# Pass three of a graph network: y transposed by VectorE, rows in node order, edges tile by tile, bias means on ScalarE

**Trace summary.** One profiled execution on the slowest core, in us unless ns is written; L12 is line 12 of the kernel. 1 busy time (PEld: TensorE's weight loads), 2 busy tenths in 40 slices (PEclk: granted clock), 3 DMA queues, 4 the chain that ended last, 5 costly groups with the idle time before them and its releaser, 6 DMA issues. The chain is left out here.

```text
span 1687.3 us, 44787 instructions
## 1 busy us (share of the span) xinstructions
PE 1539.3 (91%) x10714; PEld 1373.0 (81%) x10714; DVE 1277.8 (76%) x3977; ACT 1069.3 (63%) x2654; POOL 1162.4 (69%) x1600
## 2 busy tenths in 40 slices
PE   1699999999959999999469999999999999999996
PEld 1588888888738888888469999999999999999985
DVE  2699999999828888889436767777777777777765
ACT  0477777777727777777425666666666666666655
POOL 5588888888278888882287666666676666666421
PEclk9899999999969999999789999999999999999998
DMA  2599999999848999999554555555555555555431
GB/s 75 132 299 297 304 306 304 308 294 318 278 148 274 295 301 300 293 301 288 156 126 113 138 133 142 139 137 134 134 138 139 137 137 135 133 137 139 124 106 50
DMA packets 435212, 330.90 MB, mean 196 GB/s; under 512 B 147024, under 2 KB 350354, under 8 KB 435122
## 3 DMA queue, kind: packets, MB, share of 16 engines
q1 hardware_dynamic: 370658, 212.78, 44.2%
q10 hardware_dynamic: 45648, 78.54, 13.5%
q0 software_dynamic: 18816, 38.57, 9.1%
HBM read 188.25 MB, written 141.46 MB: 195 GB/s over the span
## 5 line engine op out<-in xcount | busy, mean ns | idle before, releaser
L981 POOL TENSOR_TENSOR node_in<-node_in,b2b_bc 128x512 f32<-128x512 f32 x98 | 128.6, 1312 | 220.2 <-PE banks L1012 220.1
L392 POOL DMA_INDIRECT erows<-x_tab,src_now x196 | 215.2, 1098 | 45.8 <-issue 35.1
L532 ACT ACTIVATE std<-mv,eps 128x4 f32<-128x4 f32 x196 | 58.1, 296 | 288.4 <-DVE mv L523 279.8
L392 POOL DMA_INDIRECT erows<-in_x_dram,src_now x196 | 206.0, 1051 | 48.6 <-issue 41.9
L392 POOL DMA_INDIRECT erows<-y_tab,src_now x196 | 202.2, 1032 | 46.5 <-issue 44.6
L356 ACT ACTIVATE part<-banks,omu_mean 128x128 f32<-128x128 f32 x392 | 122.6, 364 | 105.7 <-PE banks L326 82.0
L1151 DVE TENSOR_TENSOR aggT_lo<-banks,aggT_hi 128x512 fp32r<-128x512 f32 x98 | 67.8, 692 | 148.6 <-ACT aggT_hi L1096 148.6
L552 ACT ACTIVATE done<-val,nmr,rstd 128x128 f32<-128x128 f32 x392 | 161.1, 491 | 0.0
L1065 PE MATMUL banks<-w2b,node_hid 128*128 128x128 f32 x784 | 151.2, 274 | 1.0 <-DVE val L1147 1.0
L1066 PE MATMUL banks<-w2b,node_hid 128*128 128x128 f32 x784 | 151.6, 275 | 0.0
L368 DVE SCALAR_TENSOR_TENSOR mess_rows<-banks,u_mean,part 128x128 f32<-128x128 f32 x392 | 118.5, 344 | 41.7 <-ACT part L356 34.7
(11 more groups left out here) (192 smaller groups left out, 5084.8 us busy)
## 6 DMA issues: line engine op xcount, KB each, us to landing
window_rows<-messages SPq DMA_DIRECT2D x588, 64.0 KB
node_in<-in_x_dram SPq DMA_DIRECT2D x98, 256.0 KB
z_tab<-done SPq DMA_DIRECT2D x98, 256.0 KB
x_tab<-val ACTq DMA_DIRECT2D x98, 256.0 KB
node_in<-z_tab ACTq DMA_DIRECT2D x98, 256.0 KB
y_tab<-done ACTq DMA_DIRECT2D x98, 256.0 KB
node_in<-y_tab SPq DMA_DIRECT2D x98, 256.0 KB, 3.0
out_dram<-done SPq DMA_DIRECT2D x98, 256.0 KB, 2.3
```

The costliest lines, as they stand in the source:

```text
L392: pool.indirect_dma_start(erows[:, g.slot(8), v, :], None, table, IndirectOffsetOnAxis(ap=src_now[:, g.slot(8), v:v + 1], axis=0), bounds_ ...
L981: pool.tensor_tensor(node_in[:, n.slot(8), :, :], node_in[:, n.slot(8), :, :], b2b_bc[:, :].unsqueeze(1).to_broadcast([P, U, D]), ALU.add) ...
```

**Starting point.**

| what | value |
| --- | --- |
| time, median of 3 runs | 1686.54 us |
| the profiled execution: its time, its span | 1689.1 us, 1687.3 us |
| busy share of the span: PE, PEld, DVE, ACT, POOL | 91%, 81%, 76%, 63%, 69% |
| pass three, 1150 to 1600 us (450 us, 55 groups): busy PE | 450.00 us |
| the same stretch: busy PEld, DVE, ACT, POOL | 422.37, 323.47, 284.91, 305.37 us |
| the same stretch: granted clock, DMA share, GB/s | 1.00, 0.51, 137 |
| VectorE's transpose of the attributes, 128x256 (L1119) | 435 ns |
| ScalarE, 128x128 out of PSUM with a scale (L356) | 364 ns |
| GpSimd: `b1b_mean` 128x256 (L970), `edgeT_hi` cast (L972) | 624 ns, 400 ns |
| issue of one attribute load, four dimensions (L930), median | 589 ns |
| issue of the output store, three dimensions (L481), median | 406 ns |
| issue of one window load, two dimensions (L449), median | 333 ns |

**Computes.**

```python
h = concat([y[src], edge_attr], 1)                      # 25000 x 256
h = relu(h @ W1a + b1a) @ W1b + b1b                     # messages, 25000 x 128
agg = segment_sum(h, dst) / max(count, 1)               # mean by destination
h2 = concat([y, agg, u[batch]], 1)                      # batch is 0 everywhere
out = layernorm(y + relu(h2 @ W2a + b2a) @ W2b + b2b)
```

**Modification.**

`y_tab` has its rows in node order and is read with `src_all`-like indices; edges and nodes lie tile by tile (edge v*128+p on partition p) instead of two or four successive rows a partition. The transposed y no longer comes from TensorE: y is loaded a second time as 32x32 blocks by four more loads from SyncE, and VectorE transposes them into bank 3. The attribute loads have three dimensions instead of four. The bias means and the high part of the attributes go from GpSimd to ScalarE. `rows_of_y` is gone.

```diff
-        y_tab = nc.dram_tensor("y_tab", (NODE_GROUPS * NODES, D), F32).ap()
+        y_tab = nc.dram_tensor("y_tab", (N, D), F32).ap()
+        y_blocks = x1T
+        def store_message_tiles(sp, g, out_rows, buffer, s_ms, s_part, s_put):
...
+                    sp.dma_start(out_rows[bass.ds(at, EDGES), :].rearrange("(v p) f -> p v f", p=P),
+                                 buffer[:, g.slot(4), :, :]).then_inc(s_put[g.slot(4)], 16)
-                    store_nodes(act, n.back(4), y_tab, four_nodes, done, norm.s_y, s_put, placed=True)
+                    store_nodes(act, n.back(4), y_tab, tile_nodes, done, norm.s_y, s_put)
 # pass three, SyncE
-                            sp.dma_start(attr_blocks[a * Q:(a + 1) * Q, g.slot(2), :].rearrange("j (v b i) -> j v b i", v=V, i=Q),
-                                         edge_attr[bass.ds(at, EDGES), a * Q:(a + 1) * Q].rearrange("(b j v) i -> j v b i", v=V, j=Q)
+                            sp.dma_start(attr_blocks[a * Q:(a + 1) * Q, g.slot(2), :].rearrange("j (b i) -> j b i", i=Q),
+                                         edge_attr[bass.ds(at, EDGES), a * Q:(a + 1) * Q].rearrange("(b j) i -> j b i", j=Q)
                                          ).then_inc(s_at[g.slot(2)], 16)
+                def load_y_blocks(n):
+                    if n.real():
+                        at = sp.snap(n.base()) if not n.static else n.base()
+                        if n.follows(2):
+                            sp.wait_ge(s_T, n.back(2).done(1))
+                        for a in range(P // Q):
+                            sp.dma_start(y_blocks[a * Q:(a + 1) * Q, n.slot(2), :].rearrange("j (b i) -> j b i", i=Q),
+                                         y_tab[bass.ds(at, NODES), a * Q:(a + 1) * Q].rearrange("(b j) i -> j b i", j=Q)
+                                         ).then_inc(s_yb[n.slot(2)], 16)
                 def step(g, n):
                     load_attr(g.back(-1))
-                    store_messages(sp, g.back(4), messages[2], mess, s_ms, s_eput)
+                    store_message_tiles(sp, g.back(4), messages[2], mess, s_ms, s_part, s_eput)
-                    load_nodes(sp, n.back(-3), y_tab, four_nodes, s_x, s_T, placed=True)
+                    load_nodes(sp, n.back(-3), y_tab, tile_nodes, s_x, norm.s_v, slots=8)
+                    load_y_blocks(n.back(-3))
                     load_windows(sp, n.back(-2), messages[2], window, s_win, s_ag, s_eput if joined else None)
                     store_nodes(sp, n.back(5), out, tile_nodes, done, norm.s_y, s_put)
 # GpSimd
-                        pool.tensor_tensor(b1b_mean[:, g.slot(4), :, :], ...
-                        pool.tensor_copy(edgeT_hi[:, g.slot(2), 0:EDGES], rowsT[:, g.slot(2), :]).then_inc(s_ath, 1)
-                        pool.wait_ge(s_T, n.done(1))
+                        pool.wait_ge(s_x[n.slot(4)], n.landed(16, 4))
 # TensorE
-                        for u in range(U):
-                            mm = pe.transpose(tiles(bank[3])[:, u, :], node_in[:, n.slot(8), u, :], ident[:, :])
-                        mm.then_inc(s_T, 1)
 # ScalarE, at the end of its step
+                def attr_high(act, g):
...
+                        act.activation(edgeT_hi[:, g.slot(2), 0:EDGES], rowsT[:, g.slot(2), :], ACT.Copy).then_inc(s_ath, 1)
...
+                        for v in range(V):
+                            a = act.activation(b1b_mean[:, g.slot(4), v, :], b1b_bc[:, :], ACT.Copy, scale=at_group(inv_all, g)[:, v:v + 1])
+                    attr_high(act, g.back(-1))
 # VectorE, behind nodeT_lo of group n
+                def transpose_y(dve, n):
...
+                            dve.wait_ge(s_lo, n.back(1).done(1))
+                        dve.wait_ge(s_yb[n.slot(2)], n.landed(16 * (P // Q), 2))
+                        dve.transpose(bank[3][:, :], y_blocks[:, n.slot(2), :]).then_inc(s_T, 1)
+                    transpose_y(dve, n.back(-1))
```

More of the change, by code:

```diff
@@ L196, in build @@
         src_y = sb("src_y", [P, G + 1, V], I32)
-        src_tile = sb("src_tile", [P, G + 1, V], I32)
-        src_row = sb("src_row", [P, G + 1, V], I32)
         u_all = sb("u_all", [P, G, V])
@@ L403, in store_messages @@
                              buffer[old:P, g.slot(4), :, :]).then_inc(s_put[g.slot(4)], 16)
+        def store_message_tiles(sp, g, out_rows, buffer, s_ms, s_part, s_put):
+            if g.real():
+                at = sp.snap(g.base()) if not g.static else g.base()
+                sp.wait_ge(s_ms, g.done(1))
+                if g.last():
+                    full, part = divmod(EDGES - NEW_IN_LAST, P)
+                    sp.dma_start(out_rows[at + full * P + part:at + (full + 1) * P, :], buffer[part:P, g.slot(4), full, :]).then_inc(s_part, 16)
+                    sp.wait_ge(s_part, 16)
+                    sp.dma_start(out_rows[bass.ds(at + (full + 1) * P, (V - 1 - full) * P), :].rearrange("(v p) f -> p v f", p=P),
+                                 buffer[:, g.slot(4), full + 1:V, :]).then_inc(s_put[g.slot(4)], 16)
+                else:
+                    sp.dma_start(out_rows[bass.ds(at, EDGES), :].rearrange("(v p) f -> p v f", p=P),
+                                 buffer[:, g.slot(4), :, :]).then_inc(s_put[g.slot(4)], 16)
         def finished(eng, *signals):
@@ L461, in tile_nodes, with load_nodes @@
             return table[bass.ds(at, NODES), :].rearrange("(u p) f -> p u f", p=P)
-        def load_nodes(sp, n, table, view, s_in, s_used, placed=False):
+        def load_nodes(sp, n, table, view, s_in, s_used, placed=False, slots=4):
             if n.real():
@@ L468, in load_nodes @@
                 at = sp.snap(at) if not n.static else at
-                if n.follows(4):
-                    sp.wait_ge(s_used, n.back(4).done(1))
+                if n.follows(slots):
+                    sp.wait_ge(s_used, n.back(slots).done(1))
                 sp.dma_start(node_in[:, n.slot(8), :, :], view(table, at)).then_inc(s_in[n.slot(4)], 16)
@@ L771, in step @@
                         weights_low(dve)
-                        rows_of_y(dve)
                     n3 = n.back(3)
@@ L892, in third_phase @@
             s_eput = sems("mlp1_messages_stored", 4)
+            s_part = sem("mlp1_last_group_begun")
             s_aT = sem("mlp1_attributes_transposed")
@@ L903, in third_phase @@
             s_x = sems("nodes3_y_loaded", 4)
+            s_yb = sems("nodes3_y_blocks_loaded", 2)
             s_win = sems("nodes3_windows_loaded", 4)
@@ L951, in gpsimd @@
             def gpsimd(pool, edges, nodes):
-                top = pool.to_reg(NODE_GROUPS * NODES - 1)
+                top = pool.to_reg(N - 1)
                 def gather(g):
@@ L964, in step @@
                     if g.real():
-                        if g.follows(4):
-                            pool.wait_ge(s_ms, g.back(4).done(1))
                         if g.follows(2):
                             pool.wait_ge(s_eH, g.back(2).done(1))
-                        pool.wait_ge(s_aT, g.done(1))
-                        pool.tensor_tensor(b1b_mean[:, g.slot(4), :, :], b1b_bc[:, :].unsqueeze(1).to_broadcast([P, V, D]),
-                                           at_group(inv_all, g).unsqueeze(2).to_broadcast([P, V, D]), ALU.mult).then_inc(s_bm, 1)
-                        pool.tensor_copy(edgeT_hi[:, g.slot(2), 0:EDGES], rowsT[:, g.slot(2), :]).then_inc(s_ath, 1)
                         pool.wait_ge(s_ath, g.done(1))
@@ L988, in gpsimd @@
                 if edges:
-                    pool.wait_ge(s_y_rows, 1)
+                    pool.wait_ge(s_mn, 1)
                     fetch_sources(pool, edge_group(0), s_idx, s_eT, src_y)
@@ L1073, in scalar @@
                     all_stored(act, second.s_put, 4)
+                def attr_high(act, g):
+                    if g.real():
+                        if g.follows(2):
+                            act.wait_ge(s_eH, g.back(2).done(1))
+                        act.wait_ge(s_aT, g.done(1))
+                        act.activation(edgeT_hi[:, g.slot(2), 0:EDGES], rowsT[:, g.slot(2), :], ACT.Copy).then_inc(s_ath, 1)
+                        if g.follows(4):
+                            act.wait_ge(s_ms, g.back(4).done(1))
+                        for v in range(V):
+                            a = act.activation(b1b_mean[:, g.slot(4), v, :], b1b_bc[:, :], ACT.Copy, scale=at_group(inv_all, g)[:, v:v + 1])
+                        a.then_inc(s_bm, 1)
+                if edges:
+                    attr_high(act, edge_group(0))
                 def step(g, n):
@@ L1119, in transpose_attr @@
                         dve.transpose(rowsT[:, g.slot(2), :], attr_blocks[:, g.slot(2), :]).then_inc(s_aT, 1)
+                def transpose_y(dve, n):
+                    if n.real():
+                        if n.follows(1):
+                            dve.wait_ge(s_lo, n.back(1).done(1))
+                        dve.wait_ge(s_yb[n.slot(2)], n.landed(16 * (P // Q), 2))
```

(23 more changed lines are left out.)

**Effect.** The edit cost 18.7% of the run time.

The changed kernel takes 2004.57 us (median of 4 runs, 2000.29 to 2009.38) against 1688.11 us before (4 runs): 1.187 times as long, 95% interval 1.183 to 1.192. Passes one and two are as before: in both traces pass three begins at about 840 us, and up to there TensorE's busy time is within 1% of the old one (731.5 against 725.9 us). The 316 us are all in pass three.

What follows compares the result with a forecast made beforehand. SyncE's queue was to bound pass three at about 8.5 us a step against 8.17: 89 x 0.33 = 29 us more, less about 4 us at the node-only end, on the kernel before, gave 1711 us, range 1655 to 1780.

Steps and rivals of the forecast that it cites:

- The sign: Whole kernel: slower by over 0.5%, chance 0.65; within 0.5%, 0.10; faster by over 0.5%, 0.25.
- SyncE's queue as the limit: Pass three: 7.0 us of work plus 2.6 for y block loads less 0.7 makes 8.9 us, or 8.5, a step.
- None of them reaches 7.7 us: Pass three: VectorE 6.8 us, ScalarE about 6.3, GpSimd about 1 less, all under TensorE's 7.7 us a group.
- loses about 1 us: Pass three: GpSimd's work falls by about 1 us a group.
- a wait, which the prediction put at 0.2 us together with the address: SyncE's queue, pass three: address and wait for the four y block loads add 0.2 us a step.
- The prediction's way to a faster kernel: Pass three: loads issue in 0.33 us, SyncE stays under 7.8 us, TensorE's saving shows: 1650 us; faster had chance 0.25.
- TensorE's saving: Pass three: without y's four transposes, 0.43 us a group less, to about 7.7 us; some 40 us over 98 groups.

**Why the prediction was wrong.**

The prediction was slower, 1711 us, in 1655 to 1780 us; measured were 2004.57 us. The sign came out, but by luck: the forecast had SyncE's queue as the limit, and that is not what made the kernel slower. Mechanism and size did not come out.

**The main cause: a circle of in-order engines.** The change moves the cast of the attributes, with the bias means behind it, from GpSimd to the very end of ScalarE's step. Behind ScalarE's cast GpSimd must make the low part of the attributes and then the high part of the windows, VectorE then their low part, and then all of its step to the moments, for which ScalarE waits ahead of everything at its own step's end. One turn of the circle takes VectorE 5.63 us, ScalarE 4.50 us, GpSimd 1.18 us and 0.3 us of hand-overs: 11.63 us, against 8.17 us a step before. From VectorE's first `window_lo` of pass three to its 89th the changed kernel takes 1044.9 us, the kernel before 715.1 us: 330 us more, of which eight long steps at the turns of the loop are 27 us; the first `window_lo` comes 15.6 us earlier than before. Moving only this work to ScalarE's tail, in the kernel before, made it 1902.38 us, 214 us slower. In the changed kernel, moving only this work forward in ScalarE's step gave 1880.41 us.

**The failing step was "None of them reaches 7.7 us".** This step of the prediction compared each engine's busy time (VectorE 6.8, ScalarE 6.3 us, GpSimd less) with the 7.7 us left to TensorE, found room, and so put the waits between them at nothing. The busy times were about right: 251.8 us of VectorE and 197.2 us of ScalarE in 400 us, by steps of 12.0 us on average, are 7.6 and 5.9 us a step, and 1.06 us of VectorE's is a contention told below. But a wait needs no full engine: the question was which instruction each cast now stands behind, and which stands behind it. The diff showed it, and the waits of the kernel before between 1150 and 1600 us already had ScalarE's deviation waiting for VectorE's moments in every step:

```profile
ACT std L532 <- DVE mv L523: 161.3, 56, 3.0
```

**GpSimd "loses about 1 us" was counted as harmless.** Its bias add lost the wait for TensorE's transposes, and GpSimd itself ran late, so that the add starts with VectorE's window_lo, which then takes 1.61 us instead of 0.55 us. Holding the add back until window_lo was done brought 0.56 us, a step of 10.6 us, and 1922.62 us in one run: 82 us of the loss. In the kernel before with only the cast and the bias means moved to ScalarE's tail the same 1.61 us appear although the wait on the transposes is still there, so it is GpSimd's lateness that lines the two up. The Trainium skill (SBUF — State Buffer, "Who interferes with whom") says that a VectorE instruction with two SBUF inputs contends with a GpSimd instruction that reads SBUF, that their shared ports are an exclusive lock, and that issue order decides which of the two is held up. The trace of the changed kernel agrees: the add runs from 1539.07 to 1540.34 us, window_lo starts at 1539.14 us and ends at 1540.76 us, 0.4 us behind it, and the small copy that follows on GpSimd takes 0.51 us instead of 0.18 us.

**SyncE was the forecast limit; it was the second.** The prediction had its queue busy 8.5 to 8.9 us a step with issues of 0.41 us for each three-dimensional load. They took 0.33 to 0.35 us, and the queue works 7.8 us in an ordinary step (8.6 us on average, with the long steps). Its cost is not its length but a wait, which the prediction put at 0.2 us together with the address: the y block loads wait for a transpose that VectorE makes in the same step, and the attribute loads stand behind them. With the cast and the bias means moved forward in ScalarE's step, SyncE waits 2.0 us a step there, VectorE 1.8 us for the attribute loads, and this second circle holds ordinary steps at 9.6 to 10.9 us; with the y block loads asked for one step later as well, the kernel took 1730.33 us. The prediction's way to a faster kernel rested on issues of 0.33 us and a SyncE step under 7.8 us; both nearly came true, and the kernel was not faster.

**TensorE's saving, forecast at 0.43 us a group, brought nothing.** Its four transposes are gone, but the kernel before had next to no slack outside TensorE. VectorE there waits for ScalarE's cast of the rows, and ScalarE for VectorE's moments; the two timelines of the kernel before join end to end, with at most 0.1 us between them:

```profile
1301.99 0.42 DVE L1133 TENSOR_TENSOR edgeT_lo<-banks,edgeT_hi 128x256 fp32r<-128x256 f32 x1 [0.43 <-ACT edgeT_hi L1079]
...
1305.05 0.38 DVE L523 BATCH_NORM_AGGREGATE mv<-stats 128x2 f32<-128x6 f32 x4
...
1310.16 0.42 DVE L1133 TENSOR_TENSOR edgeT_lo<-banks,edgeT_hi 128x256 fp32r<-128x256 f32 x1 [0.53 <-ACT edgeT_hi L1079]
```

```profile
1305.46 0.30 ACT L532 ACTIVATE std<-mv,eps 128x4 f32<-128x4 f32 x1 [2.85 <-DVE mv L523]
...
1309.74 0.38 ACT L1079 ACTIVATE edgeT_hi<-banks 128x256 fp32r<-128x256 f32 x1
```

From edgeT_lo to edgeT_lo it is 8.17 us, as long as TensorE's own step. The cast at 1309.74 us also follows TensorE's transposes of the rows, which end at 1309.70 us, so this circle by itself may be some 0.2 us shorter, an estimate: with both moves in place the cast starts 0.1 us before the end of the instruction ahead of it, and here 0.1 us behind it. The Trainium skill (Perfetto Trace Analysis, "Identifying the Most-Contended Engine") says to optimize the engine with the highest occupancy first, and to judge TensorE among others by the busy share of its weight loads. That was TensorE, with weight loads busy 422 of 450 us against VectorE's 323. Here that choice did not help: no kernel that took the transposes off TensorE was faster, and by this reading of the trace, relieving it could bring no more than that 0.2 us a step. Adding y's transpose (0.64 us from its start to the next instruction's) between edgeT_lo and the moments makes 8.8 us. That is a reading of the traces: it fits the 1730.33 us and the 8.7 us steps of the kernel with both moves, and that taking VectorE's message step out of the way as well, which is not on this circle, changed nothing (1728.37 us). SyncE's queue and the transfers are not seen to hold the steps there: with both moves SyncE waits 29.3 us in 400 us for ScalarE's output, and the list of waits has none of an engine for a load, though the DMA share rose to 0.70 (the prediction estimated 0.8). But no run took y's transpose off this circle, so that it makes the last 42 us is argued and not shown.

**What to carry to other kernels.**

When work moves between engines that run in order and wait for each other, write down for the moved instruction what it now stands behind and who waits for it, and follow that until you are back where you began: here the length of the longest circle was the step, and no engine was busy for more than 76% of the time. A transfer that waits for this step's result also delays every transfer queued behind it. Placement within a step counts, and not only the engine: the same three instructions at the end or in the middle of ScalarE's step differed by 124 us.

**What the runs showed of the hardware.**

The issue time of a load changed with its form: the attribute loads took 0.589 us each with four dimensions and 0.332 us with three, for the same bytes; the y block loads with twice the pieces took 0.347 us.

At each turn of its loop the changed kernel's SyncE stands 4.3 us between the output store and the next attribute load, against 0.26 us in other steps and 0.64 us at the turns of the kernel before. With the y block loads asked for one group later it is 0.63 us again, and the packets of the instruction queue q14 fall from 98 to 58 in the whole run (57 before). Why a wait placed elsewhere changes that was not looked into.
